# Attention scores of two heads issued alternately, key tile by key tile, with the maxima products behind them

## The diff under test

`score` takes both heads in one call: it first waits until both banks are free, and then issues head 0 and head 1 of the first key tile, and head 0 and head 1 of the second. Each head still has its own bank and signals after its second product. The pair of maxima products follows both. The order of the elements, the ring and all other engines' programs are as they were.

```diff
-        def score(g, kp, j):
-
-            rows = slice(j * TILE_ROWS, j * TILE_ROWS + SHIFT_ROW + 1)
-            out = ring_free(PLACE["scores", g, kp, j])
-            if kp == 0 and j == 0:
+        def score(g, kp):
+
+            out = [ring_free(PLACE["scores", g, kp, j]) for j in range(GROUP_HEADS)]
+            if kp == 0:
                 pe.wait_ge(max_in[g % 2], (g // 2 + 1) * GROUP_HEADS * 16)
             for e in range(2):
                 kt = 2 * kp + e
-                mm = pe.matmul(out[:, e * MINE_PER_BATCH:(e + 1) * MINE_PER_BATCH],
-                               k_packs[pack_of(g)][rows, g % SLOTS, kt * P:(kt + 1) * P],
-                               q_at(g)[rows, :], start=True, stop=True)
-            mm.then_inc(ring_in, 1)
+                for j in range(GROUP_HEADS):
+                    rows = slice(j * TILE_ROWS, j * TILE_ROWS + SHIFT_ROW + 1)
+                    mm = pe.matmul(out[j][:, e * MINE_PER_BATCH:(e + 1) * MINE_PER_BATCH],
+                                   k_packs[pack_of(g)][rows, g % SLOTS, kt * P:(kt + 1) * P],
+                                   q_at(g)[rows, :], start=True, stop=True)
+                    if e == 1:
+                        mm.then_inc(ring_in, 1)
...
-                score(g, kp, 0)
+                score(g, kp)
                 if g + 2 < GROUPS:
                     max_pair(g + 2, kp)
-                score(g, kp, 1)
                 project_first_batch(g, kp)
```

## The program it belongs to

```python
def attn(x):                                   # x: (2, 1024, 256), 16 heads of 16
    q, k, v = (split(lora_linear(x, W, b, B, A)) for W, b, B, A in qkv)
    scores = einsum('bhqd,bhkd->bhqk', q, k) * 16 ** -0.5
    out = einsum('bhqk,bhkd->bhqd', softmax(scores, -1), v)
    return lora_linear(merge(out), Wo, bo, Bo, Ao)

x = x + 0.5 * ffn(layernorm(x))
x = x + attn(layernorm(x))
x = x + 0.5 * ffn(layernorm(x))
```

## Where the time went without the edit

| | |
|---|---|
| time, median of 3 runs | 431.93 us (431.58 to 432.51) |
| profiled execution: time, span of its slowest core | 434.87 us, 433.1 us |
| busy share of the span: TensorE, VectorE, ScalarE | 93%, 72%, 47% |
| busy in 361 to 375 us of the span (14.00 us): TensorE, VectorE, ScalarE | 13.59, 11.57, 11.88 us |
| L1644 scores: products, first and last start | 256; 271.5, 391.1 us |
| L1621 maxima: products, first and last start | 128; 251.4, 373.5 us |
| L1722 exponential 128x512: count, mean | 128, 594 ns |
| L1792 maximum 128x1024: count, mean | 64, 1221 ns |

### One profiled run, no edit

The page is one execution under the profiler, slowest core; times in us unless marked ns, Lnnn a source line. Parts: engine busy times, 40 slices in busy tenths (PEclk is TensorE's granted clock), DMA queues, the critical chain, the costliest instruction groups (busy, mean ns, idle before and its releaser), DMA issues.

```text
span 433.1 us, 7096 instructions; the slowest of 8 cores (422.1 to 433.1 us)
## 1 busy us (share of the span) xinstructions
PE 402.0 (93%) x2538; PEld 308.3 (71%) x2538; DVE 310.0 (72%) x649; ACT 205.0 (47%) x423; POOL 108.7 (25%) x136
## 2 busy tenths in 40 slices
PE   4895999999999999999999778899999999999796
PEld 4884887888888778888888655566656555556696
DVE  2599778868597967979647558777677877633675
ACT  1472344432344233443336323677777888743332
POOL 0654351041003133031000040023215467221220
PEclk9997999999999999999999995999999999969999
DMA  7910124001000100001341198220750320000000
GB/s 215 307 37 24 50 83 161 2 0 50 0 1 2 48 2 24 1 2 54 141 154 42 65 237 279 75 74 8 220 192 2 99 73 28 2 0 2 0 2 24
DMA packets 17458, 30.14 MB, mean 70 GB/s; under 512 B 1872, under 2 KB 9360, under 8 KB 17424
## 3 DMA queue, kind: packets, MB, share of 16 engines
q1 hardware_dynamic: 14560, 20.79, 15.0%
q10 hardware_dynamic: 2672, 8.39, 5.9%
q0 software_dynamic: 192, 0.52, 0.5%
HBM read 18.91 MB, written 10.75 MB: 68 GB/s over the span
## 4 chain that ended last, share of the span: by engine, by line
PE 79%; DVE 8%; DMA 5%; issue 3%; ACT 3%; SPq 1%; POOL 0%; ACTq 0%; DVEq 0%
PE front_ps L1659 7%; PE front_ps L1644 6%; PE ffn_gate_ps L48 6%; PE ffn_gate_ps L49 5%; PE ffn_gate_ps L50 5%; PE ffn_out_ps L703 5%; PE ffn_out_ps L705 5%; PE ffn_out_ps L704 5%; PE ffn_up_ps L50 4%; PE ffn_up_ps L48 4%; PE ffn_up_ps L49 4%; PE max_ps L1621 4%; PE front_ps L1574 2%; DMA k_stack<-x_sb 2%; DMA ffn_hidden<-in_keys 2%
## 5 line engine op out<-in xcount | busy, mean ns | idle before, releaser
L1792 DVE TENSOR_REDUCE maxima<-max_ps 128x2 f32<-128x1024 f32 x64 | 77.6, 1221 | 16.0 <-PE max_ps L1621 15.9
L810 ACT ACTIVATE ffn_tanh<-ffn_gate_ps 128x512 f32<-128x512 f32 x48 | 28.8, 599 | 108.0 <-PE ffn_gate_ps L50 108.0
L1722 ACT ACTIVATE probs<-front_ps 128x512 f32<-128x512 f32 x128 | 69.1, 594 | 10.8 <-PE front_ps L1644 9.7
L1045 DVE SCALAR_TENSOR_TENSOR ffn_gated<-ffn_tanh,ffn_gate_ps 128x512 f32<-128x512 f32 x48 | 32.9, 685 | 38.1 <-ACT ffn_tanh L810 38.1
L1659 PE MATMUL front_ps<-probs,values 128*32 128x256 f32 x512 | 41.4, 395 | 0.7 <-ACT probs L1722 0.4
L703 PE MATMUL ffn_out_ps<-ffn_hidden_hi,block 128*128 128x512 f32 x96 | 40.5, 422 | 0.0
L704 PE MATMUL ffn_out_ps<-ffn_hidden_hi,block 128*128 128x512 f32 x96 | 38.3, 399 | 0.0
L705 PE MATMUL ffn_out_ps<-ffn_hidden_lo,block 128*128 128x512 f32 x96 | 38.3, 399 | 0.0
L888 POOL TENSOR_TENSOR ffn_mix<-ffn_row_exp,ffn_expo 128x512 f32<-128x512 f32 x16 | 16.4, 1043 | 80.7 <-DVE ffn_row_exp L1012 80.7
L1036 DVE TENSOR_TENSOR ffn_hidden_lo<-ffn_hidden,ffn_hidden_hi 128x512 fp32r<-128x512 f32 x48 | 36.3, 756 | 0.1
L1527 POOL TENSOR_TENSOR inverse_sum<-turned,minus_one 128x4 f32<-128x4 f32 x15 | 15.3, 1017 | 75.7 <-ACT turned L1583 75.7
(11 more groups left out here) (301 smaller groups left out, 993.8 us busy)
## 6 DMA issues: line engine op xcount, KB each, us to landing
k_stack<-x_sb SPq DMA_DIRECT2D x12, 256.0 KB, 2.4
k_stack<-wide_blocks SPq DMA_DIRECT2D x12, 256.0 KB, 2.8
x_sb<-in_x SPq DMA_DIRECT2D x4, 512.0 KB, 8.8
k_stack<-v_rows SPq DMA_DIRECT2D x4, 512.0 KB, 5.0
x<-x_sb SPq DMA_DIRECT2D x4, 512.0 KB, 2.9
wide_blocks<-k_stack SPq DMA_DIRECT2D x1, 2048.0 KB, 9.1
k_pack<-k_stack ACTq DMA_DIRECT2D x1, 2048.0 KB, 10.0
ffn_xhi<-k_stack ACTq DMA_DIRECT2D x1, 2048.0 KB, 9.9
```

What stands on the lines that cost most here:

```text
L1045: v.scalar_tensor_tensor(out=gated[:, :], in0=tanh[:, u % 2, :], scalar=1.0, in1=gate_ps[:, u % 2, :], op0=ALU.add, op1=ALU.mult).then_inc ...
L1722: act.activation(probs[:, pair % PROBS, j, :], score_ps[:, n % RING, :], ACT.Exp, scale=SCORE_SCALE).then_inc(ring_out, 1)
L1792: v.reduce_max(maxima[:, g % 2, m // 2, m % 2, :], max_ps[:, m % 2, :, :], axis=AXIS_X).then_inc(pair_max, 1)
```

## On the chip

The kernel now needs 1.4% more time.

| | before | after |
|---|---|---|
| time, median | 432.16 us (431.58 to 432.51, 4 runs) | 437.98 us (436.65 to 439.91, 4 runs) |
| profiled execution: time, span of its slowest core | 434.87, 433.1 us | 436.65, 434.8 us |
| median span of cores 0 to 3, of cores 4 to 7 | 426.6, 424.5 us | 432.5, 431.2 us |
| attention, median of the 8 cores | 116.4 us | 121.45 us |

The ratio is 1.0145 (1.012 to 1.017): slower by 1.45%, 5.8 us. Each attention time is that of one profiled execution.

A forecast was written before the change was run, and what follows sets the result against it. The prediction took TensorE to set the pace in the attention. Pairing counted as no gain, and fifteen waits of 0.17 us added 2.6 us: 431.9 + 2.6 = 434.5 us, range 429.9 to 437.0.

The forecast's parts named there:

- No gain from alternating the heads: Attention steps: both halves of TensorE's rows overlap already, so a step still takes about 0.67 us and pairing gains nothing.
- The added wait at the turn of the maxima: At kp = 1, scores wait for the exponentials of kp = 0, starting about 0.17 us later; fifteen groups, 2.6 us.
- the way out that would have made the kernel faster: If products queue, alternating saves 0.11 us in each step with maxima; net 2.0 us less, 429.9 us; chance faster 0.24.
- some 0.04 us for the signal: At kp = 1, delay from the end of the exponentials of kp = 0 to the scores, within the 0.17 us.
- at the turns alone: Waits cost time only at the maxima's short turn, kp = 1; turns of the output and projections are long enough.
- That nothing downstream absorbs it: The 2.6 us of added waits lie wholly on TensorE's path in the attention and lengthen the kernel in full.

## Looking back

### Why the prediction had the sign right and the size too small

The forecast was 434.5 us, 2.6 us slower, in a range of 429.9 to 437.0. The measured 437.98 us is 5.8 us slower (1.45%, 1.2 to 1.7%) and outside it.

**Main cause.** Waiting for both score banks before the first score product leaves TensorE with nothing to run while ScalarE still reads the second bank; the old order ran head 0's scores and the maxima in that time. Two parts of the 5.05 us that the attention lost were measured apart ("attention" is the stretch from a core's first score product to its last). With the old order of products and only the wait for both banks added, the attention went from 116.4 to 119.45 us: 3.05 us for the wait. With the change kept whole and its two waits exchanged, so that the bank that comes free last is waited for first, the attention was 119.5 us instead of 121.45: the other 1.95 us are the order of the two waits. The ratios of the times say the same: 1.0065 (1.004 to 1.009) with the waits exchanged, 1.0145 (1.012 to 1.017) without. When the exponentials were halved, which frees the banks sooner, the change cost 1.4 us of attention instead of 5.05.

The first part can be had in another way: with only the maxima moved behind both heads, and each head waiting for its own bank alone, the attention was 119.4 us. In either case the maxima, which ran while the second bank was read, came after it, and in one step with a turn (group 5, core 4) the values product came 0.70 and 0.72 us after the end of the exponential instead of 0.48. The change does both and pays once. Nor is it enough to run the maxima in that time: with them ahead of the two waits (exchanged), the values product came 0.48 us after the exponential again, but the scores now stood behind the maxima, the next exponentials started 0.17 us after the values product instead of with it, and the attention stayed at 119.1 us.

**No gain from alternating the heads: right.** The step from the first score product to the values product took 0.67 us before and 0.66 us with the heads alternating, in steps that don't wait. With the same waits, alternating heads and the old order gave attentions of 119.5 and 119.45 us. The halves of the rows were overlapping already: before, the first maxima product is recorded 0.01 us after the first score product, in the other half of the rows. A step's scores and maxima are as many columns as eight products of 256; such products over all rows, in the projections, start 0.12 us apart, so one after another they would take some 0.96 us by this estimate, against the 0.67 us measured. The Trainium skill, TensorEngine Tiling (Array Packing), Key Properties, says that different tiles of the array can load weights and multiply in parallel; the trace agrees. So the way out that would have made the kernel faster, 0.11 us per step saved by a better queue, had nothing to save.

**The added wait at the turn of the maxima: right in the main, its size in part by luck.** Fifteen turns at 0.17 us were forecast, 2.6 us; the added wait alone measured 3.05 us. The 0.17 us came from one step of one core, where TensorE had begun kp = 0 0.36 us late for a transfer of maxima, so that ScalarE had no other work left and took the exponentials at once. On core 4 the same step started at 309.34 us, with the exponentials ending at 309.54: 0.25 us with the signal, and 15 times that would be 3.75 us. The turns don't all lose the same, and not all of the loss is at turns. With only the wait added, nine of the 16 groups became 0.2 to 0.3 us longer (medians of the cores), two 0.4 to 0.5 us, and five 0.1 us or less; of these, groups 1 and 14 have a turn and lost nothing, while the last group has no turn and lost 0.24 us. So that the sum came near is partly luck.

**The step that failed: "some 0.04 us for the signal", and at the turns alone.** For a score product with one wait the size held: before, such a product started 0.05 us after the exponential that frees its bank, and with two waits of which the second was already met it was 0.05 to 0.06 us. In the changed kernel the bank that comes free last is asked for last, and the product started 0.14 us after the exponential's end (311.00 to 311.14 at a turn on core 4). On that core 14 of the 15 turns show 0.14 us, and the same 14 show 0.05 us with the waits exchanged. The same delay came at steps that the forecast put at nothing. From kp = 2 to kp = 3 in groups 8 to 15 no turn stands between the steps; before, the scores there stood only just behind the end of an exponential that they didn't wait for (0.04 to 0.05 us in five of these groups), and in the changed kernel they started 0.14 us after it in all eight. Together the order of the waits cost 1.95 us, which the forecast did not contain: exchanging it gave back 1.10 us between the scores of kp = 0 and kp = 1, and 0.78 us between those of kp = 2 and kp = 3. How often the score instructions waited for exponentials doesn't show this part: 20 times before, 46 with the change, and still 48 with its waits exchanged.

**That nothing downstream absorbs it: right.** ScalarE and VectorE did the same work in the attention (89.4 and 83.1 us busy on core 4, against 89.0 and 83.1), TensorE waited for VectorE ahead of the maxima products 3.0 us there instead of 4.8, TensorE's gaps grew from 4.3 to 10.95 us, and the stretch became 5.0 us longer. The remaining 0.75 us of the 5.8 lie outside the attention and within the spread of the runs. The Trainium skill, TensorEngine Tiling (Array Packing), PSUM Bottleneck, warns that tiling speeds up TensorE but not the clearing of its banks; here the pair of exponentials that clears them took 1.09 us, and the scores and maxima of a step 0.67 us.

### What to carry to other kernels

Before products are reordered to overlap in the two halves of TensorE's rows, look in the trace whether they start together already; here they did, and the reorder could only add waits. Joining two waits at the head of a block costs what used to run between them: read the end of the later release against the start of the block, in several steps and on several cores. Where TensorE waits for two events in a row, try to let it wait first for the one that comes last; here that order was worth 1.95 us of 121.45.

### What the runs showed of the hardware that was not expected

The order of two waits ahead of one product on TensorE counted: with the later event waited for last, the first score product started 0.14 us after the end of the exponential that released it, and its weight load 0.11 us after; with the later event first, both started 0.05 to 0.06 us after it. Exchanging the two waits alone took 1.95 us off the attention. Why the hardware needs longer in the one case, no run here shows.

In the kernel before, the trace records a step's first score product at 309.34 us and its first maxima product at 309.35 us, while the second score product, which stands ahead of the maxima in the program, is recorded later:

```profile
309.57 0.28 PE L1644 MATMUL front_ps<-q_packs,k_pack 64*128 64x256 f32 x1
```

The Trainium skill, TensorE: Matmul & The Clock Gate, Part 3: Packing small matmuls, states that matmuls start and end strictly in program order. By these records a product of the other half of the rows started ahead of an earlier one; what is recorded as a start may hold some waiting (the first two products are recorded as 0.39 and 0.50 us long, later ones of the same sizes as 0.28 and 0.40), so the order of the real starts stays open.
